# A decoder layer on one core: norms by a negated mean, fewer first products of ones, and a new written-out order

### What does this kernel compute?

```python
x = x + attn(layernorm(x), Wq, bq, Wk, bk, Wv, bv, Wp, bp)        # causal, 16 heads
x = x + xattn(layernorm(x), ctx, ctx, mask, Wq, Wk, Wv, Wo)       # masked, 16 heads
x = x + ffn(layernorm(x), gate_W, gate_b, expert_W, expert_b)     # top 2 of 8 experts, / K

def layernorm(x, eps=1e-5):
    m = mean(x); v = var(x)
    return (x - m) / sqrt(v + eps)
```

### What was edited?

Each norm on POOL now adds a negated mean. A new small tile `shift` takes the means times -1, by one more POOL instruction of four values per partition ahead of var (two values for the half that POOL norms); the norm is then add and multiply instead of subtract and multiply. DVE's half keeps the subtraction. The order is a new string of 620 letters for 641: 97 products of ones for 118, every other step the same and somewhere else.

```diff
--- before.py
+++ after.py
@@ -87,13 +87,13 @@
 
 
 ORDER = (
-    "aqaqPVPPPwwwwwwwwwwwwwwwwwwwwwwwwwwwwwaLLLbwwaPLqaPwqwwaqbaVcqaqKwwwwwwwwwwwwwwwwwwwwwwwwwwwwwweeebe"
-    "cebebebPebwweeewwbcKeewKKeKwwweeKiewwwwwKeeicecefwsLesiwwsfsfsafswfisfsfsfsvfsvfssvvfsjsvvmbsfsdvjsf"
-    "svfscvvfsfvsfdsmvmcffscmdfsfmvfjsmsmLmvsggjvsgvsgmgsgmgsgvsmgvsgndggksdgvsgsvAkAsvAsnsAvgsAvAdsgvnAs"
-    "AnAsggvdgnsgvsgAsvgsknshsnvcxhxvxkhxvhoynxhxyxhnEhshnhxhdsholsEnshsvlhsyshsvvBsBdyBPEsBvBPsEsBvBBBvs"
-    "hoEhshoBEshsvEoEshxoxhsovxohxyxhxyFxvloElsoEsxFEvsvosssvpyyssvvFspsvCsFsCvCCCvvpCCFCEpFzCFzpCtpFptzx"
-    "xtxpxzypFxxypFxFxGytGpyttGGFwwwwzwwwwDtDGDDtDDwDDDGzGtzDtztxGGxxGxGyxxyxxtHytyHtHGHwwzHztHtHztzHwwww"
-    "wHwwwHHtttwwwwwwwwwwwwwwHwwwwzztttztztttt"
+    "aqaLLqPVPVPLPwwwwwwwwwwwwwwawwaqPaLawqbPbqacqqLKcawwwwwwwwwwwwwwwwwwwwwwwwwwwwwweeeewbwebebeebbPweKe"
+    "ewwbeKeecewweKwKKieieeKcecfewwseasLwwsfsifsfswfsfiwsfsvfsfvvsfsvsfjsvsfsvjsfsdvssvvmfsfvmcfcdsfvvmbf"
+    "sfcmsfdmfsPfmjmmssvsgjdgsgvgvsgmgsgmgsgvsgvmsgvgnksdgsgvsAkAAsnssAvdvAsAvgsAvdAsgvnAsgsngsAgnsgvsgsc"
+    "ngxxvnvxhnxyhxhyvExkhhvshnEkhxnhxhvonyshyPEhlsshshsoEsshvlBsBvBsBvEBsBvBsBEBshsvvoEshBsohhdohEssoxdh"
+    "ExovxhxyxhxoyxFEolxlFosEssvvyvosssvyFvpsvssEpFsvCsFvCsCvCsCtCCCvvpzCFpFzFCtpzwpxxxptzFxypxFpyFGpxxxp"
+    "ttGtFyzyGzwGtwwwwDDDwwDDGDtDDDGGtGzDtztxGxwxGxGyxxyxxtyHtyHHGtHwwzHzwHtHtztHzwwHwwwwHHtttwwwwwwwwwww"
+    "wwwHtwwwwzzttztztttt"
 )
 
 
@@ -204,6 +204,7 @@
         state = sb("state", [128, B, T, D])
         stats = sb("stats", [128, 3 * B, T, 6])
         moments = sb("moments", [128, 3 * B, T, 2])
+        shift = sb("shift", [128, 3 * B, T])
         var = sb("var", [128, 3 * B, T])
         rstd = sb("rstd", [128, 3 * B, T])
         normed = sb("normed", [128, 2, T, D])
@@ -469,17 +470,20 @@
                 if kind == "first_stats":
                     t = slice(2 * k, 2 * k + 2)
                     pool.wait_ge(first_moments_ready, k + 1)
+                    if k == 1:
+                        gp.tensor_scalar(shift[:, 0, t], moments[:, 0, t, 0], -1.0, None, ALU.mult)
                     link(gp.tensor_scalar(var[:, 0, t], moments[:, 0, t, 1], LN_EPS, None, ALU.add))
                     gp.tensor_tensor(rstd[:, 0, t], var[:, 0, t], minus_half[:, t], ALU.pow).then_inc(first_rstd_ready, 1)
                 elif kind == "first_norm" and k == 1:
                     pool.wait_ge(first_rstd_ready, 2)
                     for t in (2, 3):
-                        last = gp.tensor_scalar(normed[:, 0, t], state[:, 0, t], moments[:, 0, t, 0:1],
-                                                rstd[:, 0, t:t + 1], ALU.subtract, ALU.mult)
+                        last = gp.tensor_scalar(normed[:, 0, t], state[:, 0, t], shift[:, 0, t:t + 1],
+                                                rstd[:, 0, t:t + 1], ALU.add, ALU.mult)
                     last.then_inc(first_norm_ready[k], 1)
                 elif kind == "ln_stats":
                     n = 3 * b + k
                     pool.wait_ge(moments_ready, STATS[step])
+                    gp.tensor_scalar(shift[:, n], moments[:, n, :, 0], -1.0, None, ALU.mult)
                     link(gp.tensor_scalar(var[:, n], moments[:, n, :, 1], LN_EPS, None, ALU.add))
                     link(gp.tensor_tensor(rstd[:, n], var[:, n], minus_half[:], ALU.pow))
                 elif kind == "ln_norm":
@@ -490,8 +494,8 @@
                     elif i > 2:
                         wait_full(pool, ("turn_x", *NORMS[i - 3][1:]))
                     for t in range(T):
-                        last = gp.tensor_scalar(normed[:, i % 2, t], state[:, b, t], moments[:, n, t, 0:1],
-                                                rstd[:, n, t:t + 1], ALU.subtract, ALU.mult)
+                        last = gp.tensor_scalar(normed[:, i % 2, t], state[:, b, t], shift[:, n, t:t + 1],
+                                                rstd[:, n, t:t + 1], ALU.add, ALU.mult)
                     last.then_inc(norm_ready, 1)
                 elif kind == "clear" and k == "causal":
```

### What does the profiler show before the change?

The page is one execution under the profiler, slowest core; times in us unless marked ns, Lnnn a source line. Parts: engine busy times, 40 slices in busy tenths (PEclk is TensorE's granted clock), DMA queues, the critical chain, the costliest instruction groups (busy, mean ns, idle before and its releaser), DMA issues.

```text
span 277.0 us, 6747 instructions
## 1 busy us (share of the span) xinstructions
PE 258.9 (93%) x2642; PEld 140.3 (51%) x2642; DVE 207.6 (75%) x406; ACT 162.7 (59%) x223; POOL 150.5 (54%) x266
## 2 busy tenths in 40 slices
PE   8999896899988999999999969999799999998993
PEld 2554442434544444453545525367455684586583
DVE  6489997867887989987979945899338973864651
ACT  4232624989866988799977979961592009501100
POOL 7999833758869665675667694625811070032000
PEclk9999999799999999999999999999999999999999
DMA  3453364000452313400310001300004100100101
GB/s 106 110 143 94 86 165 110 2 6 4 117 152 71 82 37 105 135 9 5 100 31 2 7 2 29 98 2 8 0 11 116 38 7 2 38 2 0 38 2 39
DMA packets 21635, 14.62 MB, mean 53 GB/s; under 512 B 2788, under 2 KB 21604, under 8 KB 21604
## 3 DMA queue, kind: packets, MB, share of 16 engines
q1 hardware_dynamic: 20324, 13.61, 18.1%
q10 hardware_dynamic: 1280, 0.59, 0.8%
HBM read 2.39 MB, written 1.05 MB: 12 GB/s over the span
## 4 chain that ended last, share of the span: by engine, by line
PE 64%; DVE 17%; POOL 11%; ACT 3%; issue 2%; DMA 1%; POOLq 0%; SPq 0%; ACTq 0%
PE banks L1024 12%; POOL normed L493 8%; PE banks L1087 7%; PE banks L893 7%; PE banks L1008 7%; DVE peaks L781 6%; PE banks L884 5%; PE banks L967 4%; PE banks L1046 4%; PE banks L877 4%; PE banks L962 3%; DVE xpeaks L788 3%; POOL rstd L484 2%; PE banks L1073 2%; PE banks L1035 2%
## 5 line engine op out<-in xcount | busy, mean ns | idle before, releaser
L781 DVE TENSOR_REDUCE peaks<-banks 128x2 f32<-128x1024 f32 (+3 forms) x88 | 95.2, 1122 | 16.4 <-PE banks L967 15.8
L672 ACT ACTIVATE probs<-banks 128x1024 f32<-128x1024 f32 x80 | 79.4, 1031 | 14.3 <-PE banks L1008 13.7
L569 POOL TENSOR_SCALAR_AFFINE_SELECT probs<-probs 128x512 f32<-128x512 f32 (+1 forms) x80 | 43.2, 545 | 35.2 <-ACT probs L672 35.1
L1024 PE MATMUL banks<-probs,v_s 128*32 128x256 f32 (+3 forms) x512 | 43.2, 440 | 0.0
L677 ACT ACTIVATE xprobs<-banks 77x1024 f32<-77x1024 f32 x32 | 31.0, 1017 | 9.7 <-PE banks L1035 9.6
L493 POOL TENSOR_SCALAR normed<-state,moments,rstd 128x128 f32<-128x128 f32 x44 | 35.0, 809 | 0.7
L893 PE MATMUL banks<-ones_b 128*128 128x512 bf16 x118 | 32.1, 411 | 2.4 <-POOL minus_half L439 1.4
L1008 PE MATMUL banks<-q_stack,k_stack 64*128 64x512 bf16 (+3 forms) x256 | 30.8, 306 | 3.0 <-DMA q_stack<-peaks_t 2.4
L1087 PEld LDWEIGHTS banks<-expert_w_s,scaled 128*128 128x128 f32 x256 | 29.6, 192 | 4.9 <-issue 4.6
L1087 PE MATMUL banks<-expert_w_s,scaled 128*128 128x128 f32 x256 | 32.1, 280 | 0.0
L967 PE MATMUL banks<-k_stack,q_stack 64*128 64x512 bf16 (+3 forms) x256 | 31.9, 301 | 0.0
(11 more groups left out here) (172 smaller groups left out, 370.8 us busy)
## 6 DMA issues: line engine op xcount, KB each, us to landing
xq_stack<-parts_x SPq DMA_DIRECT2D x24, 128.0 KB, 2.4
q_stack<-parts_q SPq DMA_DIRECT2D x18, 128.0 KB, 2.5
k_stack<-parts_k SPq DMA_DIRECT2D x18, 128.0 KB, 2.5
out<-state SPq DMA_DIRECT2D x4, 256.0 KB, 2.2
state<-in_x SPq DMA_DIRECT2D x3, 256.0 KB, 2.9
q_stack<-parts_q SPq DMA_DIRECT2D x12, 64.0 KB, 2.0
expert_w_s<-in_expert_w SPq DMA_DIRECT2D x1, 512.0 KB, 4.4
xk_stack<-parts_x SPq DMA_DIRECT2D x6, 77.0 KB
```

Of the source, the lines that this page charges most:

```text
L569: gp.affine_select(out=v, in_=v, compare_op=ALU.is_ge, fill=0.0, base=0, pattern=pattern, channel_multiplier=-1).then_inc(causal_done, 1)
L672: ac.activation(probs[:, grp % 2, u], two_banks(step), ACT.Exp, scale=SCALE).then_inc(taken_by_act, 1)
L781: ve.tensor_reduce(peaks[:, f, t, :, a:a + n], two_banks(step)[:, :, 0:n * width].rearrange("p s (h k) -> p s h k", h=n), X_AXIS, ALU.max, ...
L1024: last = te.matmul(home[32 * c:32 * c + 32, 128 * kt:S], weight.rearrange("p a b -> p (a b)"), probs[:, half, unit, c % 2, col:col + S - 1 ...
```

### What were the times without the change?

| | us |
|---|---|
| median of 3 executions | 279.18 |
| lowest, highest | 278.38, 280.3 |
| the profiled execution | 278.69 |
| its span (first to last instruction) | 277.0 |

### Faster or slower?

Run time went down by 3.7%.

The changed kernel takes 269.91 us (median of 4 runs, 268.41 to 270.47) beside 279.74 us (278.38 to 282.4, 4 runs) for the kernel before: a ratio of 0.963 (95% interval 0.9545 to 0.9713), some 3.7% faster. A few executions of a kernel run slower at a lower granted clock: the ratios leave those out, the medians and ranges hold all. The profiled execution took 270.47 us, with a span of 268.5 us against 277.0, so 8.5 us of span are to be found.

A forecast was written before the change was run, and what follows sets the result against it. SP's queue, its length and start, was taken to set the end up to 47.12 us, then PE's waits for POOL's norms. Start -2.8, waits -2.5 and -1.2, tail -0.8 sum to -7.3 from 278.69: 271.4 us, range 268 to 276.3.

The forecast's parts named there:

- Start: Up to the first scores: fewer ones, an earlier second clear on DVE and SP's earlier queue give -2.8 us.
- the turned peaks are issued at 41.5: SP's queue before the first scores: issue at 44.27 moves 3.2 us earlier, less 0.42 for x3's load.
- The ones: First block of products of ones on PE, 29 to 14: first turn at 7.35 rather than 10.54, -3.2 us.
- The norm: POOL's norm instruction: add and multiply takes 0.45 us as the likelier price, instead of 0.81.
- the unchanged price: Rival: POOL's norm keeps its old price of 0.81 us per instruction, total 273.3 us; chance 0.20.
- the dearer add: Rival: adding on POOL costs more than subtracting; 286 us at 1.1 us per instruction; chance 0.04.
- Waits of turns: PE's waits for POOL's norms at turns: -2.5 and -1.2 us; at the old price -1.6 and -0.7.
- From 100 to 150 it can win nothing: Window 100 to 150 us: PE is idle for only 0.04 us, so an order gains nothing there.
- Tail: End of the kernel: add_attention of (3, 1) ahead of batch 2's expert_bias and the cheap norm give -0.8 us.
- New stalls of the order's own: Rival: the new order stalls in PE, ACT or POOL queues, 3.7 us lost, 275.5 to 277 us; chance 0.13.
- The clock rising late: Rival at the start: PE's clock rises later with 14 ones, total 277.7 us; chance 0.06.
- The clock after the stall: After PE's stall before the first scores: granted clock 0.50 from 49 to 50 again, no difference counted.

The follow-up runs named there:

- e2: The new order with the old subtracting norm and no shift, against the kernel before: 270.83 us, ratio 0.9714.
- e3: The changed kernel with 29 first products of ones again instead of 14: 273.04 us, ratio 0.9795 to the kernel before.
- e6: The changed kernel with 18 more products of ones where PE stands before the first scores: 269.1 us, ratio 0.9608 to the kernel before.
- e7: The changed kernel with another form of the norm in each batch, to find its price: 270.77 us in one run.
- e1: The old order with the new norms (shift, add, multiply), against the kernel before: 273.53 us, ratio 0.982.
- e4: The kernel before with 14 first products of ones instead of 29, nothing else changed: 279.48 us, ratio 0.9969.
- e8: The kernel before, old norms, eight steps of the order moved to part two pairs of turns: 287.82 us, ratio 1.018.
- e9: The kernel before, old norms, turns parted a second way, one turn kept behind the last spread of batch 0: 282.41 us, ratio 1.016.

### Why was the prediction right, and where its terms were not?

The time forecast was 271.4 us, the sum -7.3 against the profiled execution; the profiled execution of after is 8.2 below that of before (270.47 against 278.69). The sign and the size hold, and so does the mechanism: an earlier start, a cheaper norm, no long waits at turns. That the sum came out so near is in part luck, since two of its terms missed by 2.0 and 2.8 us in opposite directions.

**Start, forecast -2.8, measured -0.8.** The fewer ones did what was said: turn 7.32 (7.35), SP's first copy 9.48 (9.5), DVE's first peak 19.71 (19.4). The step that failed is "the turned peaks are issued at 41.5": they were issued at 43.48. From SP's first copy to the turned peaks it was 31.61 us before, and I added 0.42 for x3; it became 34.00. x3 took 0.59, and two single issues, both among the copies of k (2.79 and 4.61 us where before had 1.88 and 3.81), took 1.51 and 1.40 instead of 0.60, together 1.7. The prediction named this as what would make it wrong ("if SP waits within its row of copies"), without a price. It is no accident of one run: with the new order and all its copies ahead of the turned peaks, the row takes 34.00 us (after), 33.49 (e2), 33.91 (e3), 34.09 (e6) and 34.15 (e7); with the old one 31.61 (before), 32.15 (e1), 32.29 (e4), 32.16 (e8) and 32.23 (e9). An early start (e4) or a late one (e3) changes little, so the extra 1.8 us come with the order. x3 is 0.6 of them. The rest are single long issues; their places differ from trace to trace, but one among the six copies of k is there in after, e2, e3, e6 and e4. What causes them stays open. PE's idle time ahead of the scores was 3.05 us (about 3 was said), and 1.91 more stood at 41.72, behind the copies of k.

**The ones are worth what was said, by another measure.** e3 shows -3.1 us for them in the new order. e4 shows no gain from the same edit in the old order (0.6 us of loss to 2.3 of gain by its interval), though the scores start 2.6 earlier there. So the term was not the edit's own: it needs a stretch behind it that hands a gain on, which the prediction took for granted.

**The norm, 0.45 us forecast, 0.448 measured.** e7 settles what the rows could not: the excess belonged to the pair of operations. The two rivals that hung on it, the unchanged price and the dearer add, are refuted by that row. (The Trainium skill, GPSIMD Engine Reference, section 3.1, makes no difference between the two operations; by its 1.03 cycles per element the estimate was 0.11 us and the fixed part. The instruction of 4 elements took 0.249 us, which leaves 0.20 for the other 124 elements with add and multiply and 0.55 with subtract and multiply: about twice and five times as long. The same section gives about 1.8 cycles per element as the best case of a tight loop, by which the 124 would take an estimated 0.19 us; the fast pair agrees with that, the subtraction with neither. The measurement decides: on this chip the pair of operations matters.)

**Waits of turns, forecast -3.7, measured -6.5 for the stretch.** The waits went, but the sum took only what two pairs and part of the lesser waits lose, while all waits for norms between the first scores and the tail vanished, 5.5 us of them; the rest of the 6.5 I cannot take apart. The working of the first pair was also off: it counted four steps between add_attention of (2, 0) and the first turn where PE has two (xscores and peak), and from the end of that add_attention (153.07) to the turn of (2, 1) (160.58) PE had 7.5 us, not the 8.9 estimated; the wait went all the same, at the old price too (e2). The attribution is not borne out. I gave the 2.5 and 1.2 to the parting of turns, with 2.3 of them even at the old price; two partings by themselves gained nothing (e8, e9), the cheap norm alone clears the waits in the old order (e1), and the new order as a whole clears most of them at the old price (e2), where it gained 8.0 to 9.0 us and not the 5.4 of the sum. "The price of the norm moves the end by 2 us only" came out at 0.9 to 2.4 in the new order, not told apart from 2.

**From 100 to 150 it can win nothing.** So it was: the lead of after was 3.4 us at the add_attention of 115.24 (118.68 before) and 3.6 at 153.10 (156.73). The rest came between 190 and 237, where it grew to 8.0.

**Tail, forecast -0.8, measured -0.7.** From the first spread product of batch 2 (240.78, and 233.48 after) to the last gate it took 11.87 and takes 11.18.

**From the gate to the end, unchanged at 24.4 forecast, 23.84 measured.** From the last gate to the last finish it is 19.93 and 19.94; the output's last DMA was 0.5 shorter.

**New stalls of the order's own** showed nowhere: after the start no wait of PE is above 0.73 us. **The clock rising late** did not happen either: the block from 12.10 on takes 6.64 us as it did before. **The clock after the stall** was read too narrowly: I looked at 49 to 50 only. In before it is 0.50 from about 48.2 to 51.6, 3.4 us, with PE busy again; in after it falls at about 44.9, while PE is still idle, and stays to about 51.8, 6.8 us, of which 5.4 lie behind the first scores. "I expect the same again and count no difference" was a term put at nothing; e6 puts the whole of the low clock in after at 1.4 to 1.7 us. The edges of it in before and in after:

```profile
48.00:49.00 1.00, 1.00 (x8) 0.30 (x8) 1.00 (x1) 1.00 (x2) 0.36 (x1) 0.62 0.06 18
51.00:52.00 1.00, 1.00 (x16) 0.50 (x10) 1.00 (x2) 0.85 (x2) 1.00 (x3) 0.68 0.00 0
```

```profile
45.00:46.00 1.00, 0.00 (x0) 0.00 (x0) 0.00 (x0) 0.00 (x0) 0.00 (x0) 0.50 0.05 15
51.00:52.00 1.00, 1.00 (x16) 0.59 (x12) 1.00 (x2) 0.85 (x2) 0.46 (x2) 0.62 0.00 0
```

### What carries over to other kernels?

Two edits that remove the same wait don't add, and one of them can hide how little is left for the other: measure each alone, in the order it will live in. Where a small DMA with a consumer waiting stands in a queue behind copies that nobody needs yet, move the copies; here this gave 5.2 us more, after an order of 620 steps had been rewritten, and placing the whole block behind one consumer only moved the wait to the next. Before pricing an early gain, ask what hands it on.

### What did the runs show of the hardware?

- On POOL, a tensor_scalar of 128x128 in f32 with two scalars per partition takes 801 to 809 ns as subtract and multiply, and 444 to 448 ns as add and multiply or multiply and add.
- SP's issue of a copy of parts from SBUF to SBUF takes 0.60 us in a row of such copies, and now and then 1.2 to 2.0 (1.51 at 19.97 and 1.40 at 36.87 in after, 1.98 at 38.31 in e7), cause unknown. The issue of x3's load takes 0.42 us where it stands alone (45.85 in before) and 0.59 among the copies (22.17 in after).
- PE's granted clock fell to 0.50 (1.2 GHz) in the second of two idle times close together (1.91 us up to 41.72, 3.05 us up to 46.34), and stayed there until about 51.8 though PE was busy in 4.86 of the 5.20 us from 46 on; with products of ones put into that gap it stayed at 1.00, with 1.03 us of idle time left. The same stop of PE can be followed by a fall or not: after 2.00 us of waiting the clock stayed at 1.00 in before (165.55) and was at 0.50 a microsecond later in e4 (163.47).
- Between executions of one kernel the time goes with the mean granted clock: the kernel before took 276.07 and 276.24 us at 1.00, 278.55 to 278.72 at 0.994, 279.04 to 281.41 at 0.988, and 280.81 to 284.23 at 0.972 to 0.978.
